# State-space stage: one PSUM bank for the state sums, three for the rates, rates spread one step ahead

## The edit

The rates rotate over banks 2, 3 and 7, both halves' sums use bank 6, and TensorE spreads the rates of step n + 1 where it spread those of step n. The waits' counts follow: the rates of a step wait for the scan three steps before it, and the sums of a half wait for the evacuation of the half before.

```diff
+SUM_BANK = 6
+RATE_BANKS = (2, 3, 7)
+
+def rate_bank(n):
+    return RATE_BANKS[n % 3]
...
     def spread_rates(b, n):
...
-        pe.wait_ge(f.states, count(b, NG, n + 1 + 2))
-        pe.matmul(m.bank[2 + n % 2][:, :], chosen, f.high[:, h, 0, half, :], start=True, stop=False)
-        pe.matmul(m.bank[2 + n % 2][:, :], chosen, f.low[:, h, 0, half, :], start=False, stop=True).then_inc(f.spread, 1)
+        pe.wait_ge(f.states, count(b, NG, n + 2 + (n < NG % 3)))
+        pe.matmul(m.bank[rate_bank(n)][:, :], chosen, f.high[:, h, 0, half, :], start=True, stop=False)
+        pe.matmul(m.bank[rate_bank(n)][:, :], chosen, f.low[:, h, 0, half, :], start=False, stop=True).then_inc(f.spread, 1)
 
     def add_states(b, first):
         half, within = first // GROUPS, first % GROUPS // QUAD
         if within == 0:
-            pe.wait_ge(f.ended, count(b, HALVES, half + 1))
+            pe.wait_ge(f.ended, count(b, HALVES, half + 2))
...
-            last = pe.matmul(m.bank[6 + half][32 * quarter:32 * quarter + 32, :], f.gather[:, within, :], f.hc[:, n % 8, :],
+            last = pe.matmul(m.bank[SUM_BANK][32 * quarter:32 * quarter + 32, :], f.gather[:, within, :], f.hc[:, n % 8, :],
                              start=within == 0, stop=within == 3)
...
                     spread_inputs(now, 0)
+                    spread_rates(now, 0)
                 if n + 1 < NG:
                     spread_inputs(now, n + 1)
-                spread_rates(now, n)
+                    spread_rates(now, n + 1)
...
-                act.activation(m.bank[2 + n % 2][:, :], m.bank[2 + n % 2][:, :], ACT.Exp,
+                act.activation(m.bank[rate_bank(n)][:, :], m.bank[rate_bank(n)][:, :], ACT.Exp,
                                scale=f.rates[:, col:col + 1]).then_inc(f.decays, 1)
...
-        dve.tensor_tensor_scan(f.state[:, n % 4, :], m.bank[2 + n % 2][:, :], f.drive[:, n % 4, :], 0.0,
+        dve.tensor_tensor_scan(f.state[:, n % 4, :], m.bank[rate_bank(n)][:, :], f.drive[:, n % 4, :], 0.0,
                                ALU.mult, ALU.add).then_inc(f.states, 1)
...
-        dve.scalar_tensor_tensor(f.y[:, half, :], f.x[:, b[1] % 2, half, :], f.skip[:, half:half + 1], m.bank[6 + half][:, :],
+        dve.scalar_tensor_tensor(f.y[:, half, :], f.x[:, b[1] % 2, half, :], f.skip[:, half:half + 1], m.bank[SUM_BANK][:, :],
                                  ALU.mult, ALU.add).then_inc(f.ended, 1)
```

## The program it belongs to

```python
x_dbl = jnp.einsum('bld,ed->ble', xin, x_proj_w)
dt, Bmat, Cmat = jnp.split(x_dbl, [DT_RANK, DT_RANK + D_STATE], axis=-1)
delta = jax.nn.softplus(jnp.einsum('blr,dr->bld', dt, dt_proj_w) + dt_proj_b)
A = -jnp.exp(A_log)
deltaA = jnp.exp(jnp.einsum('bld,dn->bldn', delta, A))
deltaBu = jnp.einsum('bld,bln,bld->bldn', delta, Bmat, xin)
_, hs = jax.lax.associative_scan(combine, (deltaA, deltaBu), axis=1)   # h = deltaA * h + deltaBu
y = jnp.einsum('bldn,bln->bld', hs, Cmat) + xin * D
y = y * jax.nn.silu(z)
return jnp.einsum('bld,od->blo', y, out_proj_w)
```

## Where the time went without the edit

| | |
|---|---|
| time, median of 3 runs | 2082.9 us (2077.2 to 2083.19) |
| profiled execution: its own time | 2083.38 us |
| profiled execution: span | 2081.6 us |
| PE busy | 1668.5 us (80%) |
| DVE busy | 1583.5 us (76%) |
| ACT busy | 1076.1 us (52%) |
| POOL busy | 1012.5 us (49%) |
| scans of the stage (L1916), first and last start | 1310.4 and 1892.0 us |

### One profiled run, no edit

How to read it: one execution, slowest core, us unless ns; L and a number is a source line. 1 busy time by engine, 2 the same in 40 slices (tenths; PEclk the granted TensorE clock), 3 DMA queues, 4 the chain that set the end, 5 groups by cost and what they waited for, 6 DMA issues and landing times. The chain is left out here.

```text
span 2081.6 us, 28314 instructions
## 1 busy us (share of the span) xinstructions
PE 1668.5 (80%) x8632; PEld 974.5 (47%) x8632; DVE 1583.5 (76%) x3206; ACT 1076.1 (52%) x1980; POOL 1012.5 (49%) x841
## 2 busy tenths in 40 slices
PE   5535984999999996894559895888988998886897
PEld 2314971233333322893347782443444443434785
DVE  6995557888888884454887564899899899998665
ACT  4441652566666676563882553445545544532363
POOL 5643781222121114473315472567667667573756
PEclk9665996899999998797779897999998999997998
DMA  9703224233333300233001440000000000000253
GB/s 251 98 0 42 75 80 81 37 42 46 48 48 43 42 13 22 58 90 99 0 1 59 127 110 16 1 0 1 1 0 0 0 0 0 0 1 0 74 144 103
DMA packets 132624, 96.44 MB, mean 46 GB/s; under 512 B 15368, under 2 KB 124976, under 8 KB 132368
## 3 DMA queue, kind: packets, MB, share of 16 engines
q1 hardware_dynamic: 121360, 72.02, 17.7%
q0 software_dynamic: 11136, 22.86, 3.6%
HBM read 37.87 MB, written 37.24 MB: 36 GB/s over the span
## 5 line engine op out<-in xcount | busy, mean ns | idle before, releaser
L1982 POOL TENSOR_TENSOR m_hc<-m_state,bc 128x512 f32<-128x512 f32 x256 | 352.7, 1379 | 197.9 <-DVE m_state L1916 197.9
L1342 DVE TENSOR_REDUCE maxima<-banks 128x1 f32<-128x512 f32 x512 | 320.3, 682 | 35.8 <-PE banks L1179 34.6
L1295 ACT ACTIVATE h_p<-banks 128x512 f32<-128x512 f32 x512 | 274.7, 597 | 111.0 <-PE banks L1187 109.1
L1916 DVE TENSOR_TENSOR_SCAN m_state<-banks,m_drive 128x512 f32<-128x512 f32 x256 | 312.5, 1221 | 24.4 <-ACT banks L1841 22.4
L1841 ACT ACTIVATE banks<-banks,rates 128x512 f32<-128x512 f32 x256 | 168.6, 661 | 300.8 <-PE banks L1678 300.1
L1179 PE MATMUL banks<-ks,qs 128*128 128x512 bf16 x512 | 205.1, 403 | 38.1 <-DMA qs<-nothing 24.0
L519 ACT ACTIVATE hid<-banks,slot 128x128 f32<-128x128 f32 x616 | 182.3, 366 | 102.5 <-PE banks L419 102.1
L419 PE MATMUL banks<-xt,slot 128*128 128x128 f32 x1232 | 185.5, 289 | 13.2 <-issue 9.5
L1187 PE MATMUL banks<-qs,ks 128*128 128x512 bf16 x512 | 191.5, 383 | 3.1 <-DMA qs<-h_less 1.4
L1669 PE MATMUL banks<-high,choose 128*128 128x512 f32 x256 | 142.9, 558 | 50.7 <-DVE m_drive L1910 31.1
L1910 DVE TENSOR_TENSOR m_drive<-banks,bc 128x512 f32<-128x512 f32 x256 | 173.6, 678 | 7.1 <-PE banks L1670 6.6
(11 more groups left out here) (557 smaller groups left out, 3301.4 us busy)
## 6 DMA issues: line engine op xcount, KB each, us to landing
qs<-part SPq DMA_DIRECT2D x144, 64.0 KB
ks<-part SPq DMA_DIRECT2D x144, 64.0 KB
xg<-sorted_x SPq DMA_DIRECT2D x28, 256.0 KB
sorted_y<-ys SPq DMA_DIRECT2D x28, 256.0 KB, 2.7
xg<-rows SPq DMA_DIRECT2D x20, 258.0 KB
t1w<-in_t1w SPq DMA_DIRECT2D x16, 256.0 KB, 5.7
yg<-home SPq DMA_DIRECT2D x16, 256.0 KB, 4.2
sorted_x<-zeros SPq DMA_DIRECT2D x2, 1984.0 KB, 10.1
```

The source lines that it names most:

```text
L1295: act.activation(f.p[:, slot % 2, j, :], m.bank[5 + item % SHIFTED_BANKS][:, :], ACT.Exp, scale=1.0 / math.sqrt(HD)).then_inc(f.exps, 1)
L1342: dve.reduce_max(f.maxima[:, tile, head:head + 1], m.bank[bank][:, :], AX_X).then_inc(f.ring_read, 1)
L1916: dve.tensor_tensor_scan(f.state[:, n % 4, :], m.bank[2 + n % 2][:, :], f.drive[:, n % 4, :], 0.0, ALU.mult, ALU.add).then_inc(f.states, 1)
L1982: pool.tensor_tensor(f.hc[:, n % 8, :], f.state[:, n % 4, :], f.bc[:, now[1] % 2, 1, :], ALU.mult).then_inc(f.weighed, 1)
```

## Forecast, written ahead of the run

The prediction took VectorE's in-order chain of drive and scan to set the pace in the state-space stage, with only its idle time to win. 22 + 4 - 3 = 23 us off 2082.9 gave about 2060 us, between 2049 and 2072.

## Timing with the edit

About level: a run takes 0.33% less time than it did.

| | before | after |
|---|---|---|
| time, median of 7 runs each | 2081.18 us (2076.69 to 2084.46) | 2074.27 us (2070.78 to 2076.63) |
| ratio after / before | | 0.9967, 95% interval 0.9956 to 0.9979 |
| span of the profiled execution | 2081.6 us | 2074.8 us |
| first drive to last scan, start to start | 585.2 us | 583.2 us |
| busy in the stage of PE, DVE, ACT, POOL | | 516.79, 554.68, 285.72, 390.58 us of 589 |

A forecast was written before the change was run, and what follows sets the result against it.

The forecast's parts named there:

- Nearly all of the 22.4 us of waits for the exponential goes.: State-space stage: VectorE's scans no longer wait for ScalarE's exponential, as rates come a step earlier; 22 us gained.
- The 1.06 us preparation on ScalarE: State-space stage: the exponential came behind this ScalarE work and was late, so the scan stood 0.44 us.
- Set 3 us against it, for the drives' wait for spread inputs.: State-space stage: TensorE has less room after its preparation matmuls, so the drives' 6.6 us wait grows; 3 us lost.
- way to the other side: Steps with preparation: TensorE is the limit, waits only change name, shared bank delays 16 halves 1 us each; 2090 us; slower 0.03.
- 4 us from an earlier logarithm.: State-space stage: ScalarE runs up to a step ahead, shortening the 9.4 us wait for the logarithm; 4 us gained.
- The shared bank of the sums costs nothing.: Half 1's sums start at TensorE's step 22, which waits for scan 20 anyway; half 0's evacuation is at VectorE's step 20.
- The lead of a drive and a scan, 1899 ns, is ample.: State-space stage: the exponential gets 678 + 1221 = 1899 ns more before its scan; the lags are far under 1.9 us.

## Review

### Why the prediction missed its size

The prediction said 2060 us, between 2049 and 2072; 2074.27 us was measured. The direction was right and the gain a third of the forecast. The main cause is that TensorE sets the pace in the steps that hold preparation matmuls, in both kernels. There its turn takes 2.1 to 2.6 us from start to start, and VectorE's drive and scan take 1.7 us. A batch lasts 75.3 us before the change and 75.1 us after it. With three of the four tap products left out of the kernel after, it lasts 72 to 74 us and the whole kernel 2054.3 us. Making the exponentials earlier removes a wait that VectorE has to spend anyway.

A second, smaller cause is TensorE's clock. After the change its granted clock was at the lower of its two levels (1.2 and 2.4 GHz) in every batch from the third on up to step 1, and in the second batch in steps 1, 2, 18 and 19. In the kernel before, behind the first step of the stage, it was so only in steps that hold no preparation matmuls. With the tap products left out, the batches that began at the higher clock had no wait at steps 1 and 2. In a variant with the old order of inputs and rates at a batch's start, the batches without the lower clock in these steps took 74.3 us, and those with it in steps 18 and 19 took 75.8 us. An estimate from these traces: of the kernel after's waits about 8 us come from the lower clock (5.6 us at steps 1 and 2, and 2.3 us more at steps 4, 19 and 20 of the second batch). The rest, 3.3 us a batch, stays at the full clock too, against 4.0 us a batch of waits for inputs and exponentials before.

- **"Nearly all of the 22.4 us of waits for the exponential goes."** The wait did go, to 0.5 us. Wrong was to count it as time. It was named after ScalarE because the exponential ended last, but more than half of it belonged to TensorE's turn: with 8.2 us of TensorE's work a batch taken out of the kernel before, 10.4 of the 22.4 us were left, and at two of the three steps that hold most of these ScalarE was idle for 1.8 to 2.3 us until TensorE's rates came. The 1.06 us preparation on ScalarE that the prediction took as a reason stood in the way at step 19 alone, where the scan waited 0.44 us, against 0.37 us in the two steps before it, in which ScalarE was free.
- **"Set 3 us against it, for the drives' wait for spread inputs."** This is the term that failed. That wait grew by 25.3 us, from 6.6 to 31.9 us. The inputs still had two banks and one step of lead, and they stand ahead of the rates in TensorE's turn. When a turn is late they are late, whatever lead the rates have. The prediction had named TensorE as the real limit in these steps as its way to the other side, and gave it 3% where it should have been a term of the sum. The 2090 us there do not follow from its own terms either: 1 us in each of 16 halves on top of 2082.9 us is 2099 us.
- **"4 us from an earlier logarithm."** 6.2 us: the wait fell from 9.4 to 3.2 us. But the comparison behind it (`is_large`) got slower, from 818 to 1358 ns, and 3.8 us of it went back.
- **"The shared bank of the sums costs nothing."** Right: alone it took 2082.4 us against 2081.5 us of before, ratio 1.0002.
- **"The lead of a drive and a scan, 1899 ns, is ample."** Right as a length. With TensorE's work at its full size, the third bank without the lead took 2074.7 us, as much as the whole change, though its scans stood 20.9 us for ScalarE. Its undisturbed batches took 74.8 us against the 74.3 us of the variant with the lead, so the lead is worth some 0.5 us a batch, by this estimate, where the clock does not take it back. With 8.2 us less of TensorE's work a batch the change brought 11.7 us, but 8.9 us of that are the wait for the logarithm.

Where do the measured 7 us come from? The two profiled executions differ by 6.8 us: 2.0 us between the first drive and the last scan, 0.9 us of which is the first scan coming sooner after the first drive (2.8 us instead of 3.7), as its rates no longer stand behind the inputs of step 1. Another 2.6 us lie in the preparation of the first batch, and 2.9 us behind the last scan; 0.8 us had been lost ahead of the stage. (2.0 + 2.6 + 2.9 - 0.8 = 6.7.) In these last stretches the instructions are the same in both kernels, so that gain is not a merit of the change as far as the traces show. In the first batch's preparation TensorE's clock came up three tap matmuls sooner (0.59 us each then, instead of 1.06 us), and it did not fall again at 1275 us. That the medians of seven runs differ by 7 us too, and not by the 2 us of the stage, stays open: only one execution of each kernel has a trace. The whole change with the old order of inputs and rates at a batch's start took 2081.8 us, between 2072.1 and 2088.0 us, while its stage was 1.9 us longer than that of the change; differences of some us between such medians can't be laid to the steps alone.

### What to carry to other kernels

Before a wait is counted as gain, follow it to the engine that works without a gap in that stretch: compare its start-to-start time in those steps with the step of the engine that waits. A buffer given to one of two operand streams that come from the same in-order engine moves the wait to the other stream. A stage's average (TensorE waits somewhere, so it is not the limit) says nothing on the few steps in which it has twice the work; there the cure is less work in the turn, or the same work spread over more turns (the second was not tried). And look at where the clock is low: here the lower clock cost nothing in steps in which TensorE had time to spare, and 1.4 to 1.5 us a time in steps 18 and 19, in which it set the pace.

### What the runs showed of the hardware

An operation of VectorE that came earlier took twice as long. After the change `is_large`, SBUF to SBUF, starts while GpSimd is in L174. Both engines after:

```profile
1503.80 1.04 POOL L174 TENSOR_TENSOR xn<-x,mean_var 128x512 f32<-128x512 f32 x1
...
1504.05 1.34 DVE L1896 TENSOR_SCALAR is_large<-front_xn 128x1024 uint32<-128x1024 f32 x1 [0.45 <-ACT m_z_half L1831]
```

And before, where L174 was over and VectorE came first:

```profile
1508.13 0.69 DVE L1889 TENSOR_SCALAR is_large<-front_xn 128x1024 uint32<-128x1024 f32 x1 [1.33 <-ACT m_z_half L1824]
1508.19 1.53 POOL L178 TENSOR_TENSOR xn<-xn,rstd 128x512 f32<-128x512 f32 x1
```

1.34 us against 0.69 us for VectorE, and GpSimd's L178 took 1.53 us when it came 0.06 us behind `is_large`, against 1.04 us at 1414.67 us of the kernel after with less work for TensorE, where `is_large` was over. The Trainium skill, "SBUF — State Buffer", section "SBUF: two separate sides", says that the port pair that VectorE and GpSimd share is an exclusive lock, held for the whole instruction by whoever starts first; on VectorE's side it names operations in a two-port mode and, against a GpSimd operation that reads SBUF, those with two SBUF inputs. The trace agrees in that each was slower when it came second; it doesn't show the lock itself. And it is not so for every pair: in the kernel after with less work for TensorE, `is_large` started 0.69 us behind GpSimd's small L170 (128x4) and still took 0.68 us, while L170 took 1.40 us instead of 1.01 us.

TensorE had a longer idle stretch at each batch's end after the change (1.65 to 1.82 us in one piece, against 0.98 and 1.11 us before), and was slower at the start of the next batch: the first spreads behind 1.67 us of idle time, at 1529.38 us after, came 0.42 us apart, the later ones 0.23 us. The granted clock of the stage was 0.91 after and 0.93 before: from the first drive to the last scan TensorE was at its lower clock for 102 us after, for 71 us before, and for 78 us in the kernel with only the single bank of the sums, whose batches took 75.3 us like those of before. That the longer idle stretch brought the lower clock about was not tested by itself.
